# Cross-attention scores: K and Q as two float32r parts on two 64-row tiles instead of three bfloat16 parts on 96 rows

## The diff under test

K and Q are split into two float32r parts (high and low) instead of three bfloat16 parts, in the projection and in DRAM, which takes one ScalarE copy and one VectorE subtraction per 128 x 512 piece instead of two of each. A head's keys are cut into halves: the first 2048 keys lie on partitions 0 to 63, the others on 64 to 127, each with three products of parts on 48 rows and 16 rows for the shift by the maximum (two tiles of Q hold the same data, one with zeros in the shift rows for the maxima). A maxima matmul of one half is followed by the score matmuls of the other half, on other rows and into other banks. The order in a slot (now four slots a head, each as much work as two before) is maxima, scores, maxima, scores, two blocks of values, maxima, scores, maxima, scores. The small steps on the maxima move from VectorE to GpSimd, the flag for the clamp comes from extra matmuls instead of a VectorE reduction, the turning of the maxima takes eight small matmuls instead of two, and the division by the sum is done once for four heads. The core of the diff:

```diff
-        k_parts = dram("k_parts", (3, NH, DH, S), BF16)
-        q_parts = dram("q_parts", (3, NH, DH, T), BF16)
+        k_parts = dram("k_parts", (2, NH, DH, S), F32)
+        q_parts = dram("q_parts", (2, NH, DH, T), F32)
...
                     v.wait_ge(s_hi, 2 * n + c + 1)
-                    wait(v, s_mid, 2 * (n - 2) + c + 1)
-                    wait(v, s_low, 2 * (n - 2) + c + 1)
-                    v.tensor_tensor(rest[:, p, c, :], psum[:, 2 * p + c, :], parts[:, p, 0, c, :],
-                                    ALU.subtract).then_inc(s_rest, 1)
-                for c in range(FC):
-                    v.wait_ge(s_mid, 2 * n + c + 1)
-                    v.tensor_tensor(parts[:, p, 2, c, :], rest[:, p, c, :], parts[:, p, 1, c, :],
+                    v.tensor_tensor(parts[:, p, 1, c, :], psum[:, 2 * p + c, :], parts[:, p, 0, c, :].bitcast(F32),
                                     ALU.subtract).then_inc(s_low, 1)
 
...
-        k_st = [sb(f"k_st{n}", [ROWS, S], BF16) for n in range(BUFS)]
-        q_st = [sb(f"q_st{n}", [ROWS, T], BF16) for n in range(BUFS)]
+        HALF = S // 2
+        SHIFT = 2 * DH
+        k_st = [sb(f"k_st{n}", [P, HALF], F32R) for n in range(BUFS)]
+        q_st = [sb(f"q_st{n}", [P, T + 2], F32R) for n in range(BUFS)]
+        q_max = [sb(f"q_max{n}", [P, T], F32R) for n in range(BUFS)]
         v_st = [sb(f"v_st{n}", [P, NC * VW], F32) for n in range(BUFS)]
...
-
-                for m in range(3):
-                    first, count = (0, 3, 5)[m], 3 - m
-                    rows = slice(first * DH, (first + count) * DH)
-                    sp.dma_start(k_st[b][rows, :], k_parts[m:m + 1, h].broadcast_to([count, DH, S])).then_inc(s_kq[b], 16)
-                    sp.dma_start(q_st[b][rows, :], q_parts[0:count, h]).then_inc(s_kq[b], 16)
+                for half in range(2):
+                    base, cols = 64 * half, slice(half * HALF, (half + 1) * HALF)
+                    sp.dma_start(k_st[b][base:base + 2 * DH, :].bitcast(F32),
+                                 k_parts[0:1, h, :, cols].broadcast_to([2, DH, HALF])).then_inc(s_kq[b], 16)
+                    sp.dma_start(k_st[b][base + 3 * DH:base + 4 * DH, :].bitcast(F32),
+                                 k_parts[1, h, :, cols]).then_inc(s_kq[b], 16)
+                    for dst in (q_st[b], q_max[b]):
+                        sp.dma_start(dst[base:base + 2 * DH, 0:T].bitcast(F32), q_parts[:, h]).then_inc(s_kq[b], 16)
+                        sp.dma_start(dst[base + 3 * DH:base + 4 * DH, 0:T].bitcast(F32), q_parts[0, h]
+                                     ).then_inc(s_kq[b], 16)
...
+                outside, hi, low = (m_parts[:, :, k] for k in range(3))
+                g.wait_ge(s["raw"], h + 1)
+                wait(g, s["turned"], h)
+                g.tensor_tensor(square_m[:], raw_m[:, r % 2, :], raw_m[:, r % 2, :], ALU.mult).then_inc(s["cut"], 1)
+                g.tensor_scalar(cut_m[:], raw_m[:, r % 2, :], INSIDE, -INSIDE, ALU.min, ALU.max).then_inc(s["cut"], 1)
+                g.tensor_scalar(hi, raw_m[:, r % 2, :], INSIDE, -INSIDE, ALU.min, ALU.max).then_inc(s["cut"], 1)
+                g.wait_ge(s["cut"], 3 * (h + 1))
+                g.tensor_tensor(low, cut_m[:], hi, ALU.subtract).then_inc(s["parts"], 1)
+                g.tensor_scalar(outside, square_m[:], INSIDE * INSIDE, None, ALU.is_gt).then_inc(s["parts"], 1)
...
-            def maxima(i, r, jj):
+            def maxima(i, r, m, half):
 
                 h, b = head(i, r), r % BUFS
                 if h is None:
                     return
-                if jj == 0:
-                    pe.wait_ge(s_kq[b], 16 * 6 * (i + r // BUFS + 1))
-                wait(pe, s["m_read"], 8 * h + jj - 1)
-                qc, kb = jj // 4, 2 * (jj % 4)
-                for k in range(2):
-                    mm = pe.matmul(psum[:, M_BANK + 2 * (jj % 2) + k, :], q_st[b][0:PARTS, qc * P:qc * P + P],
-                                   k_st[b][0:PARTS, (kb + k) * 512:(kb + k + 1) * 512], start=True, stop=True)
+                if m == 0 and half == 0:
+                    pe.wait_ge(s_kq[b], 16 * KQ_LOADS * (i + r // BUFS + 1))
+                    pe.wait_ge(s_fixed[b], 6)
+                if half == 0:
+                    wait(pe, s["m_read"], 8 * h + m - 1)
+                qc, kc = m // 4, m % 4
+                rows = slice(64 * half, 64 * half + 64)
+                mm = pe.matmul(psum[:, M_BANK + 2 * (m % 2) + half, :], q_max[b][rows, qc * P:qc * P + P],
+                               k_st[b][rows, kc * 512:kc * 512 + 512], start=True, stop=True)
                 mm.then_inc(s["m_ready"], 1)
...
-            def scores(i, r, jj, odd):
+            def scores(i, r, j):
...
-                j = 2 * jj + odd
-                if j == 0:
-                    pe.wait_ge(s["row"], h + 1)
-
-                    pe.wait_ge(*((s["const"], 2 * b) if b else (s["fixed"], 3)))
+                half = 1 - j % 2
+                rows = slice(64 * half, 64 * half + 64)
+                if j < 2:
+                    pe.wait_ge(s["row"], 2 * h + 1 + half)
                 wait(pe, s["exp"], 16 * h + j - 1)
                 for k in range(2):
-                    c = 2 * j + k
-                    mm = pe.matmul(psum[:, S_BANK + j % 2, k * T:k * T + T], k_st[b][:, c * P:c * P + P],
-                                   q_st[b][:, :], start=True, stop=True)
+                    c = 2 * (j // 2) + k
+                    mm = pe.matmul(psum[:, S_BANK + half, k * T:k * T + T], k_st[b][rows, c * P:c * P + P],
+                                   q_st[b][rows, 0:T], start=True, stop=True)
                 mm.then_inc(s["s_ready"], 1)
...
-                    mm = pe.matmul(psum[32 * g:32 * g + VW, PV_BANK, 0:T], v_st[b][:, c * VW:c * VW + VW],
-                                   probs[:, r % 2, c * T:c * T + T], start=(jj == 0), stop=(jj == 7))
+                    c = 4 * n + g
+                    key = (1 - g // 2) * (NC // 2) + 2 * n + g % 2
+                    mm = pe.matmul(psum[32 * g:32 * g + VW, PV_BANK, 0:T], v_st[b][:, key * VW:key * VW + VW],
+                                   probs[:, r % 2, c * T:c * T + T], start=(n == 0), stop=(n == 7))
                 mm.then_inc(s["pv"], 1)
...
+                wait(pe, s["row"], 2 * h)
+                if r % BUFS == 2:
+                    wait(pe, s["o_read"], i + r // BUFS)
+                for base in (SHIFT, 64 + SHIFT):
+                    for qc in range(2):
+                        mm = pe.matmul(psum[base:base + 4, MISC, T:T + 2], m_parts[:, qc, :], ones[:],
+                                       start=(qc == 0), stop=(qc == 1))
+                    for qc in range(2):
+                        mm = pe.matmul(psum[base:base + 4, MISC, qc * P:qc * P + P], m_parts[:, qc, :], identb[:],
+                                       start=True, stop=True)
                 mm.then_inc(s["turned"], 1)
...
-            def slot(i, r, jj):
-                of_max, of_scores, of_values = stages(i, r, jj)
-                maxima(*of_max)
-                if jj == 6:
+            def slot(i, r, d):
+                sr, su = scores_of(r, d)
+                vr, vn = values_of(r, d)
+                maxima(i, r + 1, 2 * d, 0)
+                scores(i, sr, 4 * su)
+                maxima(i, r + 1, 2 * d, 1)
+                scores(i, sr, 4 * su + 1)
+                if d == 1:
+                    turn_maxima(i, r)
+                values(i, vr, 2 * vn)
+                values(i, vr, 2 * vn + 1)
+                if d == 3:
                     output(i, r - 2)
-                scores(*of_scores, 0)
-                if jj == 2:
-                    turn_maxima(i, r)
-                values(*of_values)
-                scores(*of_scores, 1)
+                maxima(i, r + 1, 2 * d + 1, 0)
+                scores(i, sr, 4 * su + 2)
+                maxima(i, r + 1, 2 * d + 1, 1)
+                scores(i, sr, 4 * su + 3)
 
...
-                if not odd:
-                    wait(act, s["pv"], 8 * (h - 2) + jj + 1)
-                act.activation(probs[:, r % 2, j * 512:j * 512 + 512], psum[:, S_BANK + j % 2, :],
+                if j % 2 == 0:
+                    wait(act, s["pv"], 8 * (h - 2) + j // 2 + 1)
+                act.activation(probs[:, r % 2, j * 512:j * 512 + 512], psum[:, S_BANK + 1 - j % 2, :],
                                ACT.Exp).then_inc(s["exp"], 1)
 
...
+                act.wait_ge(s["turned"], h + 1)
+                act.copy(q_st[b][SHIFT:SHIFT + 4, :], psum[SHIFT:SHIFT + 4, MISC, 0:T + 2]).then_inc(s["row"], 1)
+                act.copy(q_st[b][64 + SHIFT:64 + SHIFT + 4, :], psum[64 + SHIFT:64 + SHIFT + 4, MISC, 0:T + 2]
+                         ).then_inc(s["row"], 1)
...
-                v.wait_ge(s["row"], h + 1)
-                v.tensor_reduce(flag[96:97, r % 2:r % 2 + 1], q_st[r % BUFS][96:97, :], AX.X, ALU.max).then_inc(s["flag"], 1)
+                v.wait_ge(s["m_read"], 8 * (h + 1))
```

(198 more changed lines are left out.)

66 lines of the change are left out of this document (15 added, 51 removed).

## The program it belongs to

```python
    def _L0_xattn_ref(query, key_value, Wq, bq, Wk, bk, Wv, bv, Wo, bo):
        NUM_HEADS = 16
        CLAMP = 10000.0
        D = Cq // H
        scale = D ** (-0.5)
        q = (query @ Wq + bq).reshape(B, Nq, H, D).transpose(0, 2, 1, 3)
        k = (key_value @ Wk + bk).reshape(B, Nkv, H, D).transpose(0, 2, 1, 3)
        v = (key_value @ Wv + bv).reshape(B, Nkv, H, D).transpose(0, 2, 1, 3)
        attn = jnp.einsum('bhqd,bhkd->bhqk', q, k) * scale
        attn = jnp.clip(attn, -CLAMP, CLAMP)
        attn = jax.nn.softmax(attn, axis=-1)
        x = jnp.einsum('bhqk,bhkd->bqhd', attn, v).reshape(B, Nq, Cq)
        return x @ Wo + bo
...
    x = x + _L0_xattn_ref(_layernorm(x, axis=-1), ctx_768, ...)
    x = x + _L0_attn_ref(_layernorm(x, axis=-1), ...)
    x = x + _L0_ffn_ref(_layernorm(x, axis=-1), ...)
```

## Baseline

| | |
|---|---|
| median of 3 runs | 1672.71 us (1671.24 to 1680.41) |
| span of the profiled execution | 1667.7 us, on core 0 |
| busy in the span | TensorE 1530.9 us, weight loads 938.3, VectorE 1232.5, ScalarE 912.9, GpSimd 96.2 |
| projection, 0 to 210 us | VectorE 187.7 us busy, TensorE 174.2, DMA share 0.95 |
| middle of cross attention, 600 to 1000 us | TensorE 394.6 us of 400, VectorE 338.7, ScalarE 309.6, granted clock 1.00 |
| row maximum of two banks (VectorE) | 512 times, 1222 ns |
| weight load, mean | bfloat16 100 rows x 128: 100 ns; float32r 128 x 128: 192 ns |
| K store | 64 times, 384 KB each |

### Its profile

How to read it: one execution, slowest core, us unless ns; L and a number is a source line. 1 busy time by engine, 2 the same in 40 slices (tenths; PEclk the granted TensorE clock), 3 DMA queues, 4 the chain that set the end, 5 groups by cost and what they waited for, 6 DMA issues and landing times. The chain is left out here.

```text
span 1667.7 us, 36472 instructions
## 1 busy us (share of the span) xinstructions
PE 1530.9 (92%) x12088; PEld 938.3 (56%) x12088; DVE 1232.5 (74%) x2300; ACT 912.9 (55%) x1627; POOL 96.2 (6%) x62
## 2 busy tenths in 40 slices
PE   5988928999999999999999999978597999999999
PEld 4777703444444444444444444444375899999998
DVE  7999947888888888888888888745476655555554
ACT  2555606777777777777777777812272322222221
POOL 2222250000000000000000000002000000000000
PEclk9999958999999999999999999989698899999999
DMA  4999942222222222222222222112431111111100
GB/s 140 293 305 310 299 132 93 85 85 83 85 88 86 85 84 84 88 87 85 83 84 89 86 85 84 40 44 95 138 101 52 51 51 51 51 51 40 35 25 25
DMA packets 130295, 164.95 MB, mean 99 GB/s; under 512 B 12479, under 2 KB 104396, under 8 KB 124108
## 3 DMA queue, kind: packets, MB, share of 16 engines
q1 hardware_dynamic: 130252, 164.39, 32.2%
HBM read 111.34 MB, written 51.90 MB: 98 GB/s over the span
## 5 line engine op out<-in xcount | busy, mean ns | idle before, releaser
L676 DVE TENSOR_REDUCE mx<-psum 128x1 f32<-128x1024 f32 x512 | 623.6, 1222 | 122.4 <-PE psum L557 112.9
L643 ACT ACTIVATE probs<-psum 128x512 f32<-128x512 f32 x1024 | 609.5, 597 | 187.3 <-PE psum L574 142.8
L574 PE MATMUL psum<-q_st,k_st 100*128 100x256 bf16 x2048 | 397.0, 276 | 1.1 <-ACT q_st L658 0.3
L557 PE MATMUL psum<-k_st,q_st 96*128 96x512 bf16 x1024 | 312.4, 387 | 48.3 <-DMA q_st<-q_parts 40.6
L574 PEld LDWEIGHTS psum<-q_st,k_st 100*128 100x128 bf16 x2048 | 153.1, 100 | 331.7 <-issue 203.1
L590 PE MATMUL psum<-probs,v_st 128*17 128x256 f32 x4096 | 324.1, 385 | 0.6 <-ACT pv_sb L653 0.6
L1323 ACT ACTIVATE hid<-psum,b_cur 128x512 f32<-128x512 f32 x128 | 88.3, 690 | 251.9 <-PE psum L1291 235.0
L1303 PEld LDWEIGHTS psum<-w_parts,hid_parts 128*128 128x128 f32 x1536 | 185.4, 192 | 0.6
L1303 PE MATMUL psum<-w_parts,hid_parts 128*128 128x256 f32 x1536 | 185.6, 283 | 0.0
L1291 PE MATMUL psum<-x_parts,w_parts 128*128 128x512 f32 x768 | 180.8, 397 | 0.0
L1291 PEld LDWEIGHTS psum<-x_parts,w_parts 128*128 128x128 f32 x768 | 146.7, 192 | 31.0 <-issue 0.3
(11 more groups left out here) (166 smaller groups left out, 1617.7 us busy)
## 6 DMA issues: line engine op xcount, KB each, us to landing
k_parts<-kparts SPq DMA_DIRECT2D x64, 384.0 KB, 4.5
k_st<-k_parts SPq DMA_DIRECT2D x64, 384.0 KB
v_heads<-vals SPq DMA_DIRECT2D x16, 1088.0 KB, 8.0
v_st<-v_heads SPq DMA_DIRECT2D x64, 272.0 KB, 5.8
k_st<-k_parts SPq DMA_DIRECT2D x64, 256.0 KB
w<-in_e_w SPq DMA_DIRECT2D x16, 1024.0 KB, 5.1
ctx_a<-in_ctxT SPq DMA_DIRECT2D x32, 256.0 KB, 4.9
k_st<-k_parts SPq DMA_DIRECT2D x64, 128.0 KB
```

Of the source, the lines that this page charges most:

```text
L557: mm = pe.matmul(psum[:, M_BANK + 2 * (jj % 2) + k, :], q_st[b][0:PARTS, qc * P:qc * P + P], k_st[b][0:PARTS, (kb + k) * 512:(kb + k + 1) ...
L574: mm = pe.matmul(psum[:, S_BANK + j % 2, k * T:k * T + T], k_st[b][:, c * P:c * P + P], q_st[b][:, :], start=True, stop=True)
L643: act.activation(probs[:, r % 2, j * 512:j * 512 + 512], psum[:, S_BANK + j % 2, :], ACT.Exp).then_inc(s["exp"], 1)
L676: v.tensor_reduce(mx[:, r % 2, jj:jj + 1], psum[:, M_BANK + 2 * (jj % 2):M_BANK + 2 * (jj % 2) + 2, :], AX.XY, ALU.max).then_inc(s["m_read ...
```

## Measured

Run time went up by 11.1%.

The changed kernel takes 1860.01 us (1857.87 to 1862.93), the kernel before 1671.97 us beside it: a ratio of 1.1106, interval 1.1072 to 1.1141. That is 188 us more, and outside the range that was given.

A forecast was written before the change was run, and what follows sets the result against it. The prediction took a chain through two score banks in cross attention as the bound: 13.3 us a head, 0.3 more than before, or 19 us in all; 1672.7 + 19 = about 1692 us, range 1620 to 1752.

The forecast's parts named there:

- the chain through two score banks: Cross attention: both blocks of values stand between a slot's second and third exponential; 3.1 us a slot, 13.3 us a head.
- its rivals: Cross attention: matmuls overlap fully, 12.3 us a head, about 1625 us; or not at all, about 1740; faster 0.37, slower 0.49.
- the hand-over and the weights: Cross attention, each slot: an estimated 0.15 us for hand-over and float32r weights, whose load takes 192 ns instead of 100.
- Pairs: Cross attention: maxima matmuls streaming with score matmuls save up to 0.21 us in each of 16, 3.4 us a head.
- its 1740 us for pairs that do not: Cross attention: if maxima and score matmuls do not overlap at all, the kernel takes about 1740 us; no separate chance given.
- The projection: Before cross attention: VectorE loses two of four K subtractions a block, DMA busy 0.95; no gain or a few us lost.

## Afterwards

### Why the prediction was wrong

**The main cause of the 188 us.** The new K and Q tiles are loaded more slowly than the heads are computed. With nothing changed but the high part of K loaded as two DMAs of 16 rows, instead of one whose source repeats the 16 rows, the changed kernel took 1704.5 us and not 1860.0: 155 us of the 188 hang on that load. Loads alone gave a head every 15.8 us at the start of the stage, where no buffer had to come free first, and the stage then ran at 15.8 us a head. Between the two profiled spans lie 153 us: TensorE was idle for 97 us longer (it waited 122 us longer for loads, 152.1 against 29.7, and 28 us less for ScalarE) and busy for 56 us longer with the same 12472 matmuls. These 56 us go with the lower clock: 0.50 in a stretch behind a wait of 2.44 us, and a mean of 0.90 in mid-stage against 1.00. With that load in time the changed kernel still takes 33 us more than the kernel before, 13.6 us a head against 13.0; there the chain that the prediction named is what holds it, as shown below. With the loads of both kernels in pieces of 16 rows, the change costs 69 us.

**The step that failed.** The prediction counted the DMA engines only in the projection, and left the loads inside cross attention out of its sum and out of its rivals. So the wait for K and Q, which came to 152.1 us, was put at nothing without a reason. A DMA share of 0.27 and 86 GB/s in that stage of the kernel before looks like plenty of room. It was not: the share is a mean over 16 engines, and after the change it was lower still, 0.24, with the loads late at most heads (18 waits of TensorE in 25 heads of mid-stage); with the load cut into pieces of 16 rows it rose to 0.50, and the waits were gone. Cutting it added 3840 DMA packets, all of 4 bytes, which is 256 x 16 - 128 x 2, and cutting the loads of the kernel before added 4800, which is 320 x 16 - 64 x (3 + 2): the count that comes out if every DMA leaves one such packet on each engine that it uses, and the loads with a repeated source had used two or three, the pieces sixteen. The Trainium skill, "DMA: Bandwidth & Descriptors", in "Why a DMA increments its semaphore by 16 and not by 1", states that a DMA runs on the largest number of engines, at most 16, that divides the slowest dimension above 1 of both sides, and on the lowest-numbered ones. By that rule a source of 2 x 16 rows runs on two engines, one of 3 x 16 on three, one of 16 on sixteen, and the packet counts agree; the fullest engine would carry 357 KB a head after the change and 298 before, an estimate worked out from it. The trace agrees with the direction: the paces at the start of the stage are 15.8 and 12.6 us, a ratio of 1.26 beside 1.20 by that count and 1.13 by bytes (1232 and 1088 KB). No row here names the engine that a packet ran on.

**What the trace of before could have told.** The first maxima of the heads wait for their loads there as well, and come at the pace of the loads:

```profile
239.13 1.86 PE L557 MATMUL psum<-k_st,q_st 96*128 96x512 bf16 x4 [29.15 <-DMA q_st<-q_parts]
251.86 1.89 PE L557 MATMUL psum<-k_st,q_st 96*128 96x512 bf16 x4 [3.52 <-DMA q_st<-q_parts]
264.39 0.61 PE L557 MATMUL psum<-k_st,q_st 96*128 96x512 bf16 x2 [1.29 <-DMA q_st<-q_parts]
276.80 0.73 PE L557 MATMUL psum<-k_st,q_st 96*128 96x512 bf16 x2 [1.58 <-DMA q_st<-q_parts]
```

(276.80 - 239.13) / 3 = 12.6 us a head, beside the 13.0 us that a head took. A stage whose loads need 96% of its time has no room for a change that adds bytes and narrows the loads. Loading the K of the kernel before in pieces of 16 rows, too, brought it to 1635.8 us (ratio 0.9759, 0.9709 to 0.9809) and a head to 12.7 us: the loads already cost it something, so the 13.04 us from which the prediction started were not TensorE's pace alone.

**The step that held: the chain through two score banks.** The prediction said that both blocks of values stand between the second and the third exponential of a slot, and that a head would therefore take 13.3 us however well the pairs overlap. With the high part of K loaded 16 rows at a time, so that no head waited for it, a head took 13.6 us. One slot of that run, TensorE and ScalarE:

```profile
703.22 0.50 PE L588 MATMUL psum<-k_st,q_max 64*128 64x512 f32 x1
703.22 0.61 PE L604 MATMUL psum<-q_st,k_st 64*128 64x256 f32 x3
703.57 0.40 PE L588 MATMUL psum<-k_st,q_max 64*128 64x512 f32 x1
703.68 0.28 PE L604 MATMUL psum<-q_st,k_st 64*128 64x256 f32 x1
703.80 0.39 PE L588 MATMUL psum<-k_st,q_max 64*128 64x512 f32 x1
704.52 0.50 PE L604 MATMUL psum<-q_st,k_st 64*128 64x256 f32 x2 [0.34 <-ACT probs L689]
704.87 0.39 PE L588 MATMUL psum<-k_st,q_max 64*128 64x512 f32 x1
705.11 0.47 PE L604 MATMUL psum<-q_st,k_st 64*128 64x256 f32 x2
705.51 1.06 PE L620 MATMUL psum<-probs,v_st 128*17 128x256 f32 x16
706.50 0.49 PE L588 MATMUL psum<-k_st,q_max 64*128 64x512 f32 x1
```

```profile
703.88 1.09 ACT L689 ACTIVATE probs<-psum 128x512 f32<-128x512 f32 x2 [0.21 <-PE psum L604]
705.14 1.08 ACT L689 ACTIVATE probs<-psum 128x512 f32<-128x512 f32 x2 [0.18 <-PE psum L604]
706.63 0.37 ACT L707 COPY pv_sb<-psum 128x256 f32<-128x256 f32 x1 [0.41 <-PE psum L620]
707.14 0.60 ACT L689 ACTIVATE probs<-psum 128x512 f32<-128x512 f32 x1
```

From one end of the values to the next, 703.22 to 706.50, the slot takes 3.28 us; 3.1 was forecast. Term by term: 0.66 us from the first score to its exponential (0.43 forecast), 1.09 for two exponentials (1.2), 0.14 until the next scores (0.15 for the hand-over and the weights), 0.40 from these scores to the values (0.31), 0.99 for the values (1.0). Four such slots are 13.1 of the 13.6 us. That the chain is the cause is shown by its undoing: with one block of values moved to the slot's end, and ScalarE's copy of the finished values put behind the exponentials that it would have held up, a head took 12.1 us and the kernel 1620.4 us, 84 us less than the 1704.5 and below the kernel before (ratio 0.9692, 0.9618 to 0.9766). Moving the values alone gave nothing (1709.8 us); that copy then waited for them, 66.8 us in all. Moving the copy alone was not run, but in the rows above it held nothing up: the exponential behind it started 0.64 us after its first score (706.50 to 707.14). Part of the gain over the kernel before is the lighter load: the kernel before with its own load in pieces of 16 rows took 1635.8 us, and whether 1620.4 is below that is not clear of noise.

**Pairs.** The prediction left open whether a pair streams together; its 1740 us for pairs that do not came without a sum. They do in part: in the slot above three maxima matmuls start within 0.58 us with four score matmuls between them. In the rows of before a maxima matmul of 512 columns took 0.21 us (0.60 for two, less the mean of one, 0.39) and a score matmul of 256 columns 0.11:

```profile
619.90 0.39 PE L574 MATMUL psum<-q_st,k_st 100*128 100x256 bf16 x2
620.13 0.60 PE L557 MATMUL psum<-k_st,q_st 96*128 96x512 bf16 x2
```

At that pace two maxima and four scores one after another would put the third start at 0.86 us, and full overlap at 0.44. The Trainium skill, "TensorEngine Tiling (Array Packing)", "Tiling Modes", states that different tiles carry out weight loads and matmuls in parallel; the trace agrees in part, with these 0.58 us. Where TensorE had no gap in mid-stage, a head took 12.1 us with the pairs (values and copy moved) and 12.7 without them (the kernel before, its load in pieces of 16 rows): 0.6 us, where full overlap had been put at 3.4.

**The projection.** VectorE lost work there, 187.7 to 146.3 us busy, and the stage ran into cross attention 4.4 us later (first maxima at 243.5 against 239.1), with the DMA share at 0.96 and 304 GB/s against 269. The forecast was no gain or a few us lost, and held. With the loads of both kernels in pieces of 16 rows the first maxima start at 241.0 and at 230.7 us, so there the loss ahead of the heads is 10 us.

### What to carry to other kernels

Ahead of a change to a stage, read the pace of its loads where they are the only thing waited for, at the stage's start, and compare that with the stage's own pace; a mean share of the DMA engines does not tell it. A load whose source repeats a few rows in an outer dimension of 2 or 3 is better cut into DMAs of 16 rows each. When two streams of matmuls are paired, look at what each bank still waits for: a long block that all of a slot's banks must pass is better cut in two, and the copies on the engine that reads them moved with it.

### What the runs showed of the hardware

The same bytes a head kept the DMA engines busy for longer when more of them worked at once: 79 GB/s at a share of 0.24 is 20.6 GB/s for each busy engine, and 93 GB/s at 0.50 is 11.6. The cure works through engines side by side, not through cheaper transfers. How many engines a load used can be read from the packet counts: 3840 and 4800 packets more fit one packet of 4 bytes for each engine, with sixteen engines for a source of 16 rows and two or three for a source that repeats them two or three times. And the mean clock in mid-stage was 0.90 with 18 waits of TensorE for loads, 2.3 us each on average; with the high part of K loaded 16 rows at a time, where TensorE waited for ScalarE alone and 0.3 us at the longest, it was 1.00. Waits for loads are not the only thing that goes with a lower clock: with the values split and ScalarE's copy in its old place it was 0.94, with no wait of TensorE for a load and waits for ScalarE of up to 0.6 us.
